# Reading window positions from SBUF, once each, in a one-core graph-network kernel

## The chip, the cores and the metric

The kernel runs on one core of a Trainium2 chip. The metric is the device time of one execution in microseconds (us). The core has five engines that follow their own instruction streams and meet at semaphores: TensorE (PE in the profile), VectorE (DVE), ScalarE (ACT), GpSimd (POOL) and SyncE (SP). SyncE computes nothing here. It loads registers, waits, and issues most of the DMAs; POOL issues the gathers.

## The reference

One layer of a graph network over 12500 nodes with 128 features and 200000 edges, sorted by receiver `dst`:

```python
h = maximum(layernorm(x), 0)
rel_inputs = concatenate([h[src], h[dst], edge_attr], axis=-1)       # 200000 x 384
rel_effects = mlp(rel_inputs, re_w1, re_b1, re_w2, re_b2)            # hidden 256, relu
agg = segment_sum(rel_effects, dst, num_segments=12500)
out = x + mlp(concatenate([h, agg], axis=-1), ea_w1, ea_b1, ea_w2, ea_b2)
```

## The kernel before, in words

A first stage takes the nodes in 25 quads of 4 x 128: layer norm, relu, transposition into hT_all in SBUF, and P = h @ re_w1[0:128] + b1, which SyncE stores in DRAM (P_dram). It also finds, for each group of edges, the receivers relative to the group's first receiver (local).

The second stage goes over the edges in 112 groups of 14 tiles of 128, and in a group over 7 units of two tiles. As receivers are sorted, all receivers of a group lie in a window of 128 nodes that begins at the group's first receiver. For each tile POOL gathers 128 rows of P_dram by sender into P_in, which holds two groups (line 570, 14 gathers a group; it waits for `pre_ok`, VectorE's use of the same buffer two groups earlier). TensorE transposes the edge features (line 1084), ScalarE and VectorE split them into a high and a low part, TensorE multiplies them with the weights and adds the receivers' part by a one-hot matrix, VectorE adds the gathered rows (line 896), ScalarE and VectorE apply the relu and split again (lines 704 and 923), and TensorE sums the unit into the window's 128 rows (lines 1133 and 1134). At a group's end VectorE adds what the window held in DRAM before (line 935, win_out).

A third part, the nodes' second network, runs in the same loop 17 groups later: one tile of 128 nodes per group reads its sums (S_in), passes TensorE from line 1048 to 1072, and is finished by VectorE at line 886 (o_out).

SyncE runs `group_step` once per group, in program order. For group g: the window's position as a register value (line 385), and with it hTw, the window's columns of hT_all (line 393); then row, e_in, col, idx and a tile of zeros (lines 397 to 408), each behind a wait for its buffer. Then, for group g-2, the positions of g-2 and g-1, a wait for win_out, the store of win_out to sums_dram at the one (line 449), a wait until that store has landed, and the load of the next window at the other (line 419). Then S_in for tile g-17 (line 425) and the store of tile g-18 (line 434), behind a wait for VectorE. e_in has two buffers. Steps 4 to 15 and steps 20 to 107 are loops with four steps written out in the body; the others are written out. `Step` holds a step's number within the body (`k`) and the loop's counter (`turn`).

The position is read in `window` by `value_load`, straight from `dst` in DRAM, three times a step:

```python
return sp.value_load(dst[edge_slice(g, 1)].rearrange("(o n) -> o n", o=1), min_val=0, max_val=N - 1)
```

`either` reads a flag, a word in SBUF, in the same way on every engine (line 307), and takes the windowed path described here where no receiver lies outside its window.

Of the kernel before, what the change touches and what calls it, by code (L numbers as in the profile page):

```python
# [5 lines left out]
def bass_gnn_preln_layer_kernel(nc, x, src, dst, edge_attr, re_w1, re_b1, re_w2, re_b2,  # L6
# [19 lines left out]
    bf16, i32 = mybir.dt.bfloat16, mybir.dt.int32  # L26
# [5 lines left out]
    N, D = x.shape  # L32
# [17 lines left out]
    GE = TG * L  # L50
    NG = -(-E // GE)
    TAIL0 = E - GE
# [24 lines left out]
    with ctx:  # L77
        def sb(name, shape, dt=f32):
            return ctx.enter_context(nc.sbuf_tensor(name, shape, dt))

        def sem(name):
            return ctx.enter_context(nc.semaphore(name))
# [22 lines left out]
        ones = sb("ones", [L, L])  # L105
        zeros = sb("zeros", [L, AW])
        flag = sb("flag", [L, 1], i32)


        x_all = sb("x_all", [L, NT, D])  # L110
# [6 lines left out]
        class Lay:  # L117
# [23 lines left out]
        first = early(1)  # L141
# [67 lines left out]
        o_out = sb("o_out", [L, 2, D])  # L209

        names = """c2_in w1a_in b1_in weights_in ident0 consts zeroed dst_in first_ok lead_ok local_ok range_ok outside_ok
            faults_ok flag_ps flag_ok tail_masked row_ok local_st x_pad x_rest_in whi_ok wlo_ok fills iota_ok
            stat_ok agg_ok std_ok rstd_ok shift_ok h_ok hT_ps hT_ok hT_kept0 hT_kept1 hT_kept2 hT_kept3 x_biased P_ps P_ok P_st0 P_st1 P_st2 P_st3
            e_in0 e_in1 col_in0 col_in1 row_in0 row_in1 idx_in0 idx_in1 idx_in2 idx_in3 hTw_in0 hTw_in1
            zero_st0 zero_st1 zero_st2 zero_st3
# [5 lines left out]
        s = type("Sems", (), {n: sem(n) for n in names})  # L221
# [54 lines left out]
        def run(eng, n, step, unroll=1, loops=()):  # L276


            k = 0
            for a, b in (*loops, (n, n)):  # L280
                while k < a:
                    step(Step(k))
                    k += 1
                if b > a:
                    assert (b - a) % unroll == 0 and b <= n
                    with eng.Fori(0, (b - a) // unroll) as turn:
                        for at in range(unroll):
                            step(Step(a + at, turn, unroll, (b - a) // unroll))
                    k = b

        def rounded(a, b, unroll):

            return (a, a + max(0, b - a) // unroll * unroll)
# [19 lines left out]
        with nc.Block() as block:  # L313

            @block.sync
            def _(sp):
                def load_x(c):
                    t0, t1 = XQ[c] * QUAD, min(XQ[c + 1] * QUAD, FULL)
                    sp.dma_start(x_all[:, t0:t1, :], x_rows[:, t0:t1, :]).then_inc(x_in[c], 16)
# [3 lines left out]
                sp.dma_start(recv[NG - 1:NG, :], dst[TAIL0:E].rearrange("(g e) -> g e", e=GE)).then_inc(s.dst_in, 16)  # L323
                for c in range(1, NXC):
                    load_x(c)

                sp.wait_ge(s.x_pad, 1)
                sp.dma_start(x_all[0:REST, FULL, :], x[FULL * L:N, :]).then_inc(s.x_rest_in, 16)
# [36 lines left out]
                def edge_slice(g, size):  # L365

                    if g.turn is None:
                        e0 = TAIL0 if g.k == NG - 1 else g.k * GE
                        return slice(e0, e0 + size)
                    assert g.last < NG - 1  # L370
                    return bass.ds(g.i * GE, size)
# [8 lines left out]
                load_idx(Step(1))  # L380
                run(sp, NQ + 1, node_step, 4, [rounded(2, 10, 4), rounded(11, NQ, 4)])

                def window(g):

                    return sp.value_load(dst[edge_slice(g, 1)].rearrange("(o n) -> o n", o=1), min_val=0, max_val=N - 1)  # L385

                def load_group(g):
                    b = g.k % 2
                    node = window(g)
                    if g.least(2):  # L390
                        sp.wait_ge(s.Qw_ps, g.i - 1)
                        apart(sp)
                    sp.dma_start(hTw[:, b, :], hT_all[:, bass.ds(node, WIN)]).then_inc(hTw_sem[b], 16)  # L393
                    if g.least(2):
                        sp.wait_ge(s.dist_ok, PAIRS * (g.i - 1))
                        apart(sp)
                    sp.dma_start(row[:, b, :], local_row_dram[bass.ds(g.i, 1), :].rearrange("o e -> (o e)").partition_broadcast(L)).then_inc(row_sem[b], 16)
                    if g.least(2):
                        sp.wait_ge(s.eT_ps, PAIRS * (g.i - 1))
                        apart(sp)  # L400
                    sp.dma_start(e_in[:, b, :, :], edge_attr[edge_slice(g, GE), :].rearrange("(p t) d -> p t d", t=TG)).then_inc(e_sem[b], 16)
                    if g.least(2):
                        sp.wait_ge(s.oh_ok, PAIRS * (g.i - 1))
                        apart(sp)
                    sp.dma_start(col[:, b, :], local_dram[bass.ds(g.i, 1), :].rearrange("o (p t) -> (o p) t", t=TG)).then_inc(col_sem[b], 16)

                def zero_tile(t):
                    sp.dma_start(sums_dram[t.span(L), :], zeros[:, :]).then_inc(zero_sem[t.k % 4], 16)

                def load_window(g, node, tiles):  # L410

                    if g.least(1):
                        sp.wait_ge(s.win_st, 16 * g.i)
                    for t in tiles:
                        if t.within(NZ):
                            sp.wait_ge(zero_sem[t.k % 4], 16 * t.uses(4))
                    if g.turn is not None:
                        apart(sp)
                    sp.dma_start(win[:, :], sums_dram[bass.ds(node, WIN), :]).then_inc(s.win_in, 16)
# [16 lines left out]
                def group_step(g):  # L436
                    if g.within(NG):
                        load_group(g)
                    if g.back(-2).within(NG):
                        load_idx(g.back(-2))  # L440
                    if g.back(-4).within(NZ):
                        zero_tile(g.back(-4))
                    stored = g.back(2)
                    if stored.within(NG):
                        node = window(stored)
                        node_after = window(g.back(1)) if g.back(1).within(NG) else None
                        sp.wait_ge(s.win_ok, stored.i + 1)
                        apart(sp)
                        sp.dma_start(sums_dram[bass.ds(node, WIN), :], win_out[:, stored.k % 2, :]).then_inc(s.win_st, 16)
                        if g.back(1).within(NG):  # L450
                            load_window(g.back(1), node_after, [g.back(-1)])
                        elif stored.k == NG - 1:
                            sp.wait_ge(s.win_st, 16 * NG)
                    t = g.back(LAG + 2)
                    if t.within(NTR):
                        load_sums(t)
                    if t.back(1).within(NTR):
                        store_out(t.back(1))

                def windowed():  # L460
                    sp.wait_ge(s.local_st, 32)
                    for b in range(4):
                        sp.wait_ge(hT_kept[b], 16 * ((NQ + 3 - b) // 4))
                    sp.wait_ge(s.zeroed, 1)
                    for t in range(4):
                        zero_tile(Step(t))
                    run(sp, 2, lambda g: (load_window(Step(0), window(Step(0)), [Step(t) for t in range(3)]) if g.k == 1 else None, group_step(g)))
                    loops = [(a - 2, b - 2) for a, b in GROUP_LOOPS]
                    run(sp, NSTEP + 1 - 2, lambda g: group_step(g.back(-2)), 4, loops)

                def general():
# [36 lines left out]
                    run(sp, NTR + 1, node_tile, 2, [rounded(4, NTR - 1, 2)])  # L508

                either(sp, windowed, general)  # L510
                for b in range(2):
                    sp.wait_ge(o_st[b], 16 * ((NTR + 1 - b) // 2))
# [681 lines left out]
```

## Time and profile before

| | |
|---|---|
| median of 3 runs | 2142.72 us (2141.43 to 2145.71) |
| the profiled execution's own time | 2142.28 us |
| its span, first to last instruction | 2140.5 us |
| PE busy | 1890.9 us, 88% |
| PEld (weight loads, beside PE) busy | 1817.6 us, 85% |
| DVE busy | 1758.8 us, 82% |
| POOL busy | 1521.4 us, 71% |
| ACT busy | 1518.8 us, 71% |
| DMA moved | 462.80 MB, mean 216 GB/s |

The profile is that of one execution. Busy times don't count waits, register loads or DMA issues; an engine's sequencer, which does these, stands with a q behind the engine's name (SPq). The chain of waits goes back from the last instruction, at each step to what released it. No engine is busy all the time, so the question is which sequence of waits sets the pace in the edge stage, from about 116 us to the end.

### The profile page before, as it was taken

What the parts mean: (1) busy time and instruction counts of PE and PEld (TensorE: products, weight loads), DVE (VectorE), ACT (ScalarE), POOL (GpSimd) and SP (SyncE); (2) the same over time, 40 slices, a digit from 0 to 9 for tenths busy, and PEclk for the clock granted to TensorE, in tenths of its full rate; (3) what the DMA queues carried; (4) which work ended last, traced back from release to release, by engine and by line L of the source; (5) the groups of instructions that cost most, each with busy time, mean ns of one, the idle gap of its engine ahead of it and who ended that gap; (6) DMA issues with size and microseconds to landing.
All of it is one profiled execution on the core that took longest, in us unless ns stands there. A gap on an engine that the chain in (4) does not pass through costs nothing.

```text
span 2140.5 us, 59898 instructions
## 1 busy us (share of the span) xinstructions
PE 1890.9 (88%) x14932; PEld 1817.6 (85%) x14932; DVE 1758.8 (82%) x3874; ACT 1518.8 (71%) x3792; POOL 1521.4 (71%) x1608
## 2 busy tenths in 40 slices
PE   4768888889899899899899998999899998989998
PEld 3568888888888898899888888888889888989897
DVE  6968888888788888888888888888888888888885
ACT  4657676776777777777777777777777777777774
POOL 2467777777777777777777777777777777677770
PEclk9989999999999999999999999999999999999997
DMA  8777667777777777777777777777777777777772
GB/s 245 255 240 220 215 207 220 210 204 215 220 219 218 216 225 221 218 221 220 220 220 220 220 221 219 220 219 220 219 216 218 220 220 215 210 220 215 222 221 62
DMA packets 257429, 462.80 MB, mean 216 GB/s; under 512 B 72656, under 2 KB 172536, under 8 KB 257384
## 3 DMA queue, kind: packets, MB, share of 16 engines
q1 hardware_dynamic: 181688, 256.34, 38.2%
q0 software_dynamic: 75264, 205.62, 32.9%
q10 hardware_dynamic: 432, 0.33, 0.1%
q8 instruction: 17, 0.28, 0.1%
q14 instruction: 28, 0.23, 0.0%
HBM read 397.39 MB, written 50.83 MB: 209 GB/s over the span
## 4 chain that ended last, share of the span: by engine, by line
SPq 28%; DMA 22%; PE 15%; issue 14%; DVE 11%; POOL 7%; ACT 3%; DVEq 1%; ACTq 0%; POOLq 0%
SPq L385 18%; DMA e_in<-in_edge_attr 10%; POOL area L570 7%; DMA sums_dram<-win_out 5%; DMA S_in<-sums_dram 3%; DVE bank L896 3%; DMA area<-P_dram,idx 2%; PE bank L1084 2%; SPq L393 2%; PE bank L1102 2%; PE bank L1103 1%; DVE hlo L923 1%; PE bank L1105 1%; PE bank L1104 1%; PE bank L1106 1%
## 5 line engine op out<-in xcount | busy, mean ns | idle before, releaser
L570 POOL DMA_INDIRECT area<-P_dram,idx x1568 | 1482.6, 946 | 498.0 <-issue 429.4
L704 ACT ACTIVATE hhi<-bank 128x512 fp32r<-128x512 f32 x784 | 473.0, 603 | 305.7 <-DVE bank L896 217.7
L896 DVE TENSOR_TENSOR bank<-bank,area 128x512 f32<-128x512 f32 x784 | 543.7, 694 | 101.2 <-PE bank L1106 57.5
L923 DVE SCALAR_TENSOR_TENSOR hlo<-bank,hhi 128x512 fp32r<-128x512 f32 x784 | 537.6, 686 | 7.0 <-ACT hhi L704 2.1
L1102 PE MATMUL bank<-whi,ehi 128*128 128x256 f32 x1568 | 513.4, 327 | 7.5 <-DVE hlo L923 7.0
L907 DVE TENSOR_TENSOR elo<-bank,ehi 128x256 fp32r<-128x256 f32 x784 | 329.4, 420 | 211.7 <-ACT ehi L698 208.4
L1133 PE MATMUL bank<-hhi,oh 128*128 128x258 f32 x1568 | 476.2, 324 | 0.0
L1105 PE MATMUL bank<-Qhi,ohT 128*128 128x256 f32 x1568 | 446.5, 285 | 0.0
L1103 PE MATMUL bank<-wlo,ehi 128*128 128x256 f32 x1568 | 446.3, 285 | 0.0
L1104 PE MATMUL bank<-whi,elo 128*128 128x256 f32 x1568 | 443.4, 283 | 0.0
L1106 PE MATMUL bank<-Qlo,ohT 128*128 128x256 f32 x1568 | 440.5, 281 | 0.0
L1134 PE MATMUL bank<-hlo,oh 128*128 128x258 f32 x1568 | 415.8, 285 | 0.0
L668 ACT ACTIVATE dist<-row,minus_part 128x256 f32<-128x256 bf16 x784 | 392.7, 501 | 17.2 <-DMA row<-local_row_dram 17.2
L708 ACT ACTIVATE ohT<-dist,one_col 128x256 fp32r<-128x256 f32 x784 | 395.5, 504 | 0.0
L1084 PE MATMUL bank<-ident,e_in 128*128 128x128 f32 x1568 | 307.0, 278 | 98.4 <-DMA e_in<-in_edge_attr 57.0
L915 DVE TENSOR_TENSOR oh<-bank,col 128x256 fp32r<-128x256 f32 x784 | 325.4, 415 | 0.0
L1102 PEld LDWEIGHTS bank<-whi,ehi 128*128 128x128 f32 x1568 | 301.2, 192 | 21.0 <-issue 17.9
L698 ACT CAST ehi<-bank 128x256 fp32r<-128x256 f32 x784 | 291.2, 371 | 24.9 <-PE bank L1106 17.1
L1133 PEld LDWEIGHTS bank<-hhi,oh 128*128 128x128 f32 x1568 | 302.8, 193 | 2.9
L1134 PEld LDWEIGHTS bank<-hlo,oh 128*128 128x128 f32 x1568 | 302.6, 193 | 2.9
L1103 PEld LDWEIGHTS bank<-wlo,ehi 128*128 128x128 f32 x1568 | 304.0, 194 | 0.0
L1105 PEld LDWEIGHTS bank<-Qhi,ohT 128*128 128x128 f32 x1568 | 302.5, 193 | 0.0
(74 smaller groups left out, 2162.5 us busy)
## 6 DMA issues: line engine op xcount, KB each, us to landing
e_in<-in_edge_attr SPq DMA_DIRECT2D x112, 896.0 KB
row<-local_row_dram SPq DMA_DIRECT2D x112, 448.0 KB, 4.9
area<-P_dram,idx POOLq DMA_INDIRECT x1568
sums_dram<-zeros SPq DMA_DIRECT2D x116, 129.0 KB
win<-sums_dram SPq DMA_DIRECT2D x112, 129.0 KB
sums_dram<-win_out SPq DMA_DIRECT2D x112, 129.0 KB
P_dram<-area SPq DMA_DIRECT2D x25, 512.0 KB, 3.4
S_in<-sums_dram SPq DMA_DIRECT2D x98, 129.0 KB
```

The lines of the kernel that those rows point to most:

```text
L570: nc.gpsimd.indirect_dma_start(out=P_in[:, b, t, :], out_offset=None, in_=P_dram[:, :], in_offset=bass.IndirectOffsetOnAxis(ap=idx[:, g.k ...
L704: nc.scalar.activation(hhi[:, v.k % 2, :, 0:HID], pre[v.k % 2], ACT.Relu).then_inc(s.hi_ok, 1)
L708: nc.scalar.activation(ohT[:, u.k % 2, :, :].rearrange("p t e -> p (t e)"), dist[:, u.k % 2, :], ACT.Relu, bias=one_col[:, 0:1], scale=-1. ...
L896: nc.vector.tensor_tensor(pre[b], pre[b], P_in[:, g.k % 2, 2 * at:2 * at + 2, :], ALU.add).then_inc(s.pre_ok, 1)
L923: nc.vector.scalar_tensor_tensor(hlo[:, b, :, 0:HID], pre[b], 0.0, hhi[:, b, :, 0:HID].bitcast(f32), ALU.max, ALU.subtract).then_inc(s.lo_ ...
L1102: nc.tensor.matmul(o, ehi[:, b, of_tile], whi[:, :], start=True, stop=False)
L1103: nc.tensor.matmul(o, ehi[:, b, of_tile], wlo[:, :], start=False, stop=False)
L1104: nc.tensor.matmul(o, elo[:, b, of_tile], whi[:, :], start=False, stop=False)
L1105: nc.tensor.matmul(o, ohT[:, b, t, :], Qhi[:, g.k % 2, :], start=False, stop=False)
L1106: mm = nc.tensor.matmul(o, ohT[:, b, t, :], Qlo[:, g.k % 2, :], start=False, stop=True)
L1133: nc.tensor.matmul(o, oh[:, b, t, :], hhi[:, b, t, :], start=(at == 0 and t == 0), stop=False)
L1134: mm = nc.tensor.matmul(o, oh[:, b, t, :], hlo[:, b, t, :], start=False, stop=(at == PAIRS - 1 and t == 1))
```

## The change

The first receivers of all 112 groups are put into a new SBUF tile, begins, one row of 112 integers. Two DMAs at the start write it, behind the loads of x: one reads every 1792nd word of `dst`, the other the first receiver of the last group, which begins at TAIL0. `window` loads a register from begins. It keeps what it has loaded in a dictionary by step, loop and counter, for the steps of the same loop body that come up to three steps later, so that a step which needs the position of g-2 or g-1 takes the register loaded before. At the head of a loop's body nothing is kept from ahead of it. SyncE waits for both DMAs (`begins_in`, 32) ahead of the edge stage.

```diff
+        begins = sb("begins", [1, NG], i32)
...
                 for c in range(1, NXC):
                     load_x(c)
+                with nc.allow_non_contiguous_dma(reason="the first receiver of every group"):
+                    sp.dma_start(begins[:, 0:NG - 1], dst[0:(NG - 1) * GE].rearrange("(o g e) -> o g e", o=1, e=GE)[:, :, 0]).then_inc(s.begins_in, 16)
+                    sp.dma_start(begins[:, NG - 1:NG], dst[TAIL0:TAIL0 + 1].rearrange("(o n) -> o n", o=1)).then_inc(s.begins_in, 16)
...
+                windows = {}
+
                 def window(g):
 
-                    return sp.value_load(dst[edge_slice(g, 1)].rearrange("(o n) -> o n", o=1), min_val=0, max_val=N - 1)
+                    key = (g.k, g.turn is None, g.unroll * (g.loops - 1))
+                    if key not in windows:
+                        for old in [w for w in windows if w[1:] != key[1:] or w[0] < g.k - 3]:
+                            del windows[old]
+                        windows[key] = sp.value_load(begins[0:1, bass.ds(g.i, 1)], min_val=0, max_val=N - 1)
+                    return windows[key]
...
                     sp.wait_ge(s.zeroed, 1)
+                    sp.wait_ge(s.begins_in, 32)
                     for t in range(4):
```

The first place where the instructions differ is SyncE's stream in the second loop of the edge stage, at the head of its second step, between the store of a tile (out_x) and the request of hTw. `in_dst_ptr` is the address of `dst`, `in_dst` the word that is read. Before:

```order
L434 DMA out_x<-o_out 128x128
L385 TENSOR_LOAD in_dst_ptr
L385 ISA
L385 REGISTER_ALU
L385 TENSOR_LOAD in_dst
L385 ISA x2
L393 ISA
L393 DMA hTw<-hT_all 128x128
```

After the change, at the same place (line numbers are 10 or 11 higher):

```order
L445 DMA out_x<-o_out 128x128
L395 ISA
L395 TENSOR_LOAD begins
L395 ISA x2
L404 ISA
L404 DMA hTw<-hT_all 128x128
```

Two loads have become one, of a word in SBUF.

The second place is further down in the same step on SyncE, between the request that fills a tile with zeros and the store of win_out. Before:

```order
L408 DMA sums_dram<-zeros 128x258
L385 TENSOR_LOAD in_dst_ptr
L385 REGISTER_ALU
L385 TENSOR_LOAD in_dst
L385 ISA x2
L385 TENSOR_LOAD in_dst_ptr
L385 REGISTER_ALU
L385 TENSOR_LOAD in_dst
L385 ISA x2
L449 ISA
L449 DMA sums_dram<-win_out 128x258
```

After the change:

```order
L419 DMA sums_dram<-zeros 128x258
L460 DMA sums_dram<-win_out 128x258
L424 REGISTER_ALU
L430 ISA
L430 DMA win<-sums_dram 128x258
```

All four loads are gone from this step, and from the third and fourth of the body; in the body's first step two loads of begins stand here.

## Rows read from the trace of the kernel before

**Rows 1.** The page, chain that ended last, share of the span by line.

```profile
SPq L385 18%; DMA e_in<-in_edge_attr 10%; POOL area L570 7%; DMA sums_dram<-win_out 5%; DMA S_in<-sums_dram 3%; DVE bank L896 3%; DMA area<-P_dram,idx 2%; PE bank L1084 2%; SPq L393 2%; PE bank L1102 2%; PE bank L1103 1%; DVE hlo L923 1%; P
```

**Rows 2.** Line 570: ns min/median/max, start of the first and last in us.

```profile
L570 POOL DMA_INDIRECT area<-P_dram,idx x1568: 940/946/1098, 116.3 to 2086.9; - x196
```

**Rows 3.** Timeline, POOL: start us, duration us, what, idle before and its releaser.

```profile
117.71 0.95 POOL L570 DMA_INDIRECT area<-P_dram,idx  x1 [0.30 <-issue]
...
292.67 0.95 POOL L570 DMA_INDIRECT area<-P_dram,idx  x1 [0.30 <-issue]
...
1522.77 0.95 POOL L570 DMA_INDIRECT area<-P_dram,idx  x1 [0.30 <-issue]
...
2086.89 0.94 POOL L570 DMA_INDIRECT area<-P_dram,idx  x1 [0.30 <-issue]
```

**Rows 4.** Waits of POOL, 1520 to 2090 us: total us, times, longest us.

```profile
POOL area L570 <- DVE bank L896: 28.8, 64, 2.0
```

**Rows 5.** Timeline, SyncE's queue, line 434 near both ends of the loop.

```profile
493.97 0.36 SPq L434 DMA_DIRECT2D out_x<-o_out  x1
...
2082.94 0.34 SPq L434 DMA_DIRECT2D out_x<-o_out  x1
```

**Rows 6.** Timeline, VectorE: the 71st and the last of line 896.

```profile
298.73 0.69 DVE L896 TENSOR_TENSOR bank<-bank,area 128x512 f32<-128x512 f32 x1
...
2112.99 0.69 DVE L896 TENSOR_TENSOR bank<-bank,area 128x512 f32<-128x512 f32 x1
```

**Rows 7.** Waits of VectorE, 200 to 420 us.

```profile
DVE bank L896 <- DMA area<-P_dram,idx: 31.3, 13, 3.7
```

**Rows 8.** Chain in order of time, 1050 to 1070 us: start us, us, what.

```profile
1050.68 0.36 SPq L434
...
1051.18 1.11 SPq L385
...
1052.52 0.62 SPq L385
...
1055.10 7.76 DMA e_in<-in_edge_attr
...
1068.23 0.36 SPq L434
```

**Rows 9.** Chain in order of time, 1014 to 1034 us.

```profile
1020.45 4.08 SPq L385
...
1024.64 0.80 SPq L385
...
1025.73 1.20 SPq L385
...
1027.03 0.62 SPq L385
...
1031.59 2.39 DMA S_in<-sums_dram
```

**Rows 10.** Line 385: ns min/median/max, start of the first and last.

```profile
L385 SPq TENSOR_LOAD <-in_dst_ptr x336: 983/1218/4196, 115.8 to 2114.3; - x168
L385 SPq TENSOR_LOAD <-in_dst x336: 609/630/1917, 117.7 to 2115.5; - x168
```

**Rows 11.** Line 307, SyncE's load of the flag.

```profile
L307 SPq TENSOR_LOAD <-flag x1: 1060/1060/1060, 111.6 to 111.6; - x1
```

**Rows 12.** Waits of SyncE's queue, whole span: line 302 is the wait's helper.

```profile
SPq L302 <- DVE win_out L935: 21.3, 13, 3.8
```

**Rows 13.** Timelines of SyncE's queue and of ScalarE in the first stage.

```profile
37.32 0.47 SPq L337 DMA_DIRECT2D c<-in_L_gnn_ea_b  x1
...
41.47 0.58 ACT L647 COPY e_in<-bank 128x512 f32<-128x512 f32 x1 [0.29 <-DMA hT_all<-e_in]
```

**Rows 14.** Chain in order of time, after the last line 896.

```profile
2116.78 2.21 DMA sums_dram<-win_out
...
2119.08 2.07 DMA S_in<-sums_dram
```

More of the change, by code:

```diff
@@ L211, in bass_gnn_preln_layer_kernel @@
         names = """c2_in w1a_in b1_in weights_in ident0 consts zeroed dst_in first_ok lead_ok local_ok range_ok outside_ok
-            faults_ok flag_ps flag_ok tail_masked row_ok local_st x_pad x_rest_in whi_ok wlo_ok fills iota_ok
+            faults_ok flag_ps flag_ok tail_masked row_ok local_st x_pad x_rest_in whi_ok wlo_ok fills iota_ok begins_in
             stat_ok agg_ok std_ok rstd_ok shift_ok h_ok hT_ps hT_ok hT_kept0 hT_kept1 hT_kept2 hT_kept3 x_biased P_ps P_ok P_st0 P_st1 P_st2 P_st3
```

## The prediction, made before the changed kernel ran

> **What bounds the kernel now.** I read the page's chain of waits first. Its largest share is not an engine that computes: 18% of the chain is line 385 on SyncE's own queue, the register loads of `window` [rows 1]. That says where time passes on one path, not what is won by taking it away, so I looked next for the engine with the least room. It is POOL: its 1568 gathers last 0.946 us each, from 116.3 to 2086.9 us [rows 2]. From the second gather (117.71) to the 1126th (1522.77) there are 1124 steps, 1405.06 us, 1.250 us per gather, with the same 0.30 us between two of them [rows 3]. Fourteen of these make 17.50 us per group of edges. Nothing in this change touches that, so it is a floor: 116.30, 1.41 to the second gather, 1566 x 1.250 = 1957.5, and 0.94 for the last one give 2076.2 us as the earliest end of the gathers. The trace has 2086.89 + 0.94 = 2087.83 [rows 3]. So POOL loses only 11.6 us in all, and all of it after 1520 us, where it waits up to 2.0 us at a time for line 896, which must have read a buffer before it is filled again [rows 4].
>
> The other engines do not keep this pace. Line 434 stores a tile once per group; from 493.97 to 2082.94 us it does so 89 times more, 17.85 us per group [rows 5], 0.35 us over the gathers' 17.50. Early on, line 896 follows its gathers closely: the 141st and 142nd gathers belong to the 71st unit of two edge tiles, the second ends at 292.67 + 0.95 = 293.62, and the 71st line 896 starts at 298.73, 5.1 us later; in that stretch VectorE waits for gathers by name, 31.3 us in 13 waits [rows 3, 6, 7]. The last line 896 starts at 2112.99, 25.2 us after the last gather [rows 3, 6]. The account closes: 20.1 us of added lag and 11.6 us of POOL's waits are 31.7 us, and 89 x 0.35 is 31. Once VectorE is so far behind that both buffers of P_in are full, the lag stops growing and becomes POOL's wait.
>
> What holds the others at 17.85 is a loop through SyncE. One turn of it stands in the chain [rows 8]: store of a tile at 1050.68, the two register loads from 1051.18 to 1053.14 (1.11 and 0.62 us and what lies between), then the wait, address and issue steps until e_in is asked for at 1055.10, its 7.76 us in flight, and through TensorE's transposes, ScalarE and VectorE to the next store at 1068.23. That is 17.55 us, with 1.96 us of loads. A second path leaves the same store [rows 9]: past the head's pair and the six DMA issues it runs through two more pairs, from 1020.45 to 1025.43 (its pointer load, behind the six issues, took 4.08 us) and from 1025.73 to 1027.65, to the window's store and the S_in request at 1031.59, which lands 2.39 us later and releases TensorE.
>
> **What the change removes.** Before, each of three values per step costs SyncE a load of a pointer and a load of the value, both from DRAM: medians 1.22 and 0.63 us [rows 10]. The change leaves one load from SBUF at the head of each step; the two values for the window are already in registers, except in the first of four steps in the loop, which loads three. What such a load costs is not in the loop of before. The nearest row is the flag, a word of SBUF that SyncE loads into a register: 1.06 us [rows 11]. Its bounds are the least value load, 0.61 us, and the slowest pointer load, 4.20 us [rows 10]. I take 1.06, because it is the same instruction on the same memory, and add 0.09 for the address step and gaps. The 1.96 us become 1.15, and the turn 17.55 - 0.81 = 16.7 us. That is under 17.50, so the gathers become the bound, by 0.8 us per group.
>
> The Trainium skill, on the page DMA: Bandwidth & Descriptors, section Latency and other measured facts, gives a floor of about 600 ns for such a register load. The value loads reach it (0.61 us) but the flag does not (1.06) [rows 10, 11]; by the page's figure the turn would be an estimated 16.3 us, and by the row 16.7, and the end of the kernel is the gathers' either way.
>
> The S_in path loses more: 4.98 and 1.92 us of its loads go in three of four steps, and 0.8 at the head. It cannot all come back, since the store of a window must wait for line 935's sum. That sum was late only 13 times in 112 groups, 21.3 us together [rows 12], so some of the freed time turns into that wait; it comes before S_in, which is then still several us earlier than now. In the first of four steps, two loads at 1.15, the first perhaps at the 4.08 of the row behind six issues, leave this path no worse than before.
>
> **What the change adds.** Two DMAs on SyncE's queue behind the x loads, and a wait that ends long before it is reached. One such strided load with 4-byte pieces, the ea biases at line 337, took SyncE 0.47 us to issue [rows 13]. So the first hT copy out, and the copies behind it, move back by about 1 us. ScalarE waited 0.29 us for the first of them [rows 13], so a delay here is felt at once, but only by a stage in which VectorE is the busy one. I take nothing; up to 2 us if the issues queue behind the x loads.
>
> **The sum.** The gathers end at 2076.2 us. The last line 896 follows with the early lag, 5.1 us: 2081.3. From it to the end of the span nothing of the change lies on the path: the last window's store at 2116.78, the S_in request at 2119.08, and then two node tiles one after the other [rows 14]; 2140.5 - 2112.99 = 27.5 us. Span 2108.8, 31.7 less. The profiled execution took 2142.28 us, 1.8 over its span, and the median of the three runs is 2142.72, 0.4 over that. So 2108.8 + 1.8 + 0.4 = 2111 us.
>
> **Rivals.** (a) The loop through SyncE stays the bound. For it: the margin is only 0.8 us, the mean turn is 17.85 and not the 17.55 of the row, and e_in's flight may lengthen. Against: up to 420 us VectorE waits for gathers, with the same e_in traffic [rows 7]. If the turn only falls to 17.6 to 17.7, the lag grows by 0.1 to 0.2 us x 89, 9 to 18 us, without reaching POOL: 2120 to 2129 us. (b) Slower: the load from SBUF costs more than the pair from DRAM. It decides at 1.96 us. If at the head of a step it takes the 4.08 us of the load behind six issues, the turn grows by 2.2 us, 89 x 2.2 = 196: about 2340 us. Against it: only one DMA issue stands ahead of the head load, and the flag's row is half the deciding value. (c) No difference: the loads are hidden behind another wait of the same length, such as line 935's sum or the transfer of the window's store, 2139 to 2147 us. Against it stands that both paths above contain the loads with no wait beside them. That the change would not do what it says is excluded by the order of instructions: the pairs are gone.
>
> **How the numbers follow.** Gathers as the bound, 2106 to 2117 us: 0.74. Rival (a), 2117 to 2130: 0.17. (c): 0.05. (b): 0.03; 0.01 for something still faster. The predicted time is the first case's, 2111. The range starts at 2105: with no lag at all left it would be 2111 - 5.1, and 1 us for the spread of runs. It ends at 2128, which takes in most of (a) and the 2 us of the start. A difference of 0.2%, about 4 us, is what a measurement of this kernel can tell from none. Faster 0.92, same 0.05, slower 0.03.
>
> **What would show it.** In the changed profile: POOL's gaps all 0.30 us, the last gather ending near 2076; line 896 about 5 us behind its gathers to the end, with waits for gathers named throughout; line 434 every 17.50 us; head loads of about 1.06 us; line 385's successor small in the chain and POOL large. A steady growth of the lag means (a); a head load over 1.96 us means (b). If the gathers end at 2076 and the time is still over 2125, my tail of 27.5 us is wrong.

## The result, and the profile after

The changed kernel takes 2108.83 us (median of 10 runs, 2107.87 to 2110.87); the kernel before took 2144.84 us beside it (10 runs, 2134.59 to 2152.73). The ratio is 0.9835, 95% interval 0.9817 to 0.9854: 36 us, or 1.65%, faster. The forecast was 2111 us.

| | before | after |
|---|---|---|
| profiled execution | 2142.28 us | 2109.81 us |
| its span | 2140.5 us | 2108.0 us |
| first gather starts | 116.30 us | 116.73 us |
| last gather ends | 2087.83 us | 2077.12 us |
| last add of gathered rows starts (line 896, now 908) | 2112.99 us | 2080.74 us |
| from there to the end | 27.5 us | 27.3 us |
| DMA moved | 462.80 MB | 462.79 MB |

On the page after, the chain of waits by line begins like this, where line 385 stood before [rows 1]:

```profile
POOL area L582 30%; DMA area<-P_dram,idx 14%; PE bank L1114 3%; DMA e_in<-in_edge_attr 3%; PE bank L1118 2%; PE bank L1115 2%; PE bank L1117 2%; PE bank L1116 2%; DVE bank L908 2%; DVE hlo L935 2%; PE bank L1145 2%; PE bank L1146 2%; PE bank L1096 2%; DVE oh L927 1%; SPq L320 1%
```

The gathers and their landings are now 44% of it, and the register loads no longer appear among the large entries. The gathers themselves (line 582, columns as in [rows 2]) are as long as they were, and POOL's waits after the change (total us, times, longest us) are:

```profile
L582 POOL DMA_INDIRECT area<-P_dram,idx x1568: 942/946/1098, 116.7 to 2076.2; - x196
```

```profile
POOL area L582 <- issue: 435.4, 1429, 0.3
POOL area L582 <- DVE bank L908: 42.0, 138, 0.3
```

No gap is longer than 0.3 us, where before single ones reached 2.0 [rows 4]. From 118.13 us, the second gather, to the last one POOL never waits longer than that. The store of a tile, line 445, that answers to [rows 5]:

```profile
489.58 0.36 SPq L445 DMA_DIRECT2D out_x<-o_out  x1
...
2048.49 0.34 SPq L445 DMA_DIRECT2D out_x<-o_out  x1
```

These are 89 groups apart, (2048.49 - 489.58) / 89 = 17.52 us per group, against 17.85 before and 17.50 for fourteen gathers. VectorE's wait for gathers runs through the whole execution instead of mostly the first fifth, and its last line 908 starts 2080.74 - 2077.12 = 3.6 us after the last gather's end (25.2 before, [rows 3, 6]). First the wait after the change, then the timeline's last gather and last line 908:

```profile
DVE bank L908 <- DMA area<-P_dram,idx: 152.2, 102, 3.3
```

```profile
2076.18 0.94 POOL L582 DMA_INDIRECT area<-P_dram,idx  x1 [0.30 <-issue]
...
2080.74 0.70 DVE L908 TENSOR_TENSOR bank<-bank,area 128x512 f32<-128x512 f32 x1 [1.02 <-DMA area<-P_dram,idx]
```

SyncE's loads of a position (ns min/median/max, as [rows 10]) and what its queue waits for (as [rows 12]):

```profile
L395 SPq TENSOR_LOAD <-begins x166: 263/268/617, 116.3 to 2048.9; - x166
```

```profile
SPq L303 <- DVE win_out L947: 446.9, 112, 8.4
SPq L303 <- DVE o_out L898: 326.2, 97, 8.5
```

A load takes 0.27 us, a quarter of the 1.06 us that the flag's had taken. SyncE has become a queue that waits: for the window's sum in each of the 112 groups, 4.0 us on average, where before it came too late for that sum in all but 13.

For the experiments I use one more number of the trace: the time from the store of a tile to the request of e_in in the next step, between the issue rows of lines 434 and 401, as a mean over the 90 steps 21 to 110. It is 4.44 us before and 2.80 us after. I call it the head's time.

### The profile page after: what moved, and what is told of

The parts are those of the page before. It is cut to its first block, busy times and chain, and to the rows that moved or that the text cites. A ratio compares the mean times of both kernels' runs of the same rounds, so it can differ in the third digit from the quotient of the medians.

```text
span 2108.0 us, 58711 instructions
## 1 busy us (share of the span) xinstructions
PE 1897.3 (90%) x14932; PEld 1821.2 (86%) x14932; DVE 1760.6 (84%) x3874; ACT 1517.7 (72%) x3792; POOL 1521.7 (72%) x1608
## 2 busy tenths in 40 slices
DMA packets 257544, 462.79 MB, mean 220 GB/s; under 512 B 72772, under 2 KB 172652, under 8 KB 257500
## 4 chain that ended last, share of the span: by engine, by line
POOL 30%; PE 23%; DMA 17%; issue 15%; DVE 10%; SPq 3%; ACT 1%; POOLq 1%; DVEq 0%; ACTq 0%
POOL area L582 30%; DMA area<-P_dram,idx 14%; PE bank L1114 3%; DMA e_in<-in_edge_attr 3%; PE bank L1118 2%; PE bank L1115 2%; PE bank L1117 2%; PE bank L1116 2%; DVE bank L908 2%; DVE hlo L935 2%; PE bank L1145 2%; PE bank L1146 2%; PE bank L1096 2%; DVE oh L927 1%; SPq L320 1%
## 5 line engine op out<-in xcount | busy, mean ns | idle before, releaser
L1118 PE MATMUL bank<-Qlo,ohT 128*128 128x256 f32 x1568 | 445.7, 284 | 0.0
L1096 PEld LDWEIGHTS bank<-ident,e_in 128*128 128x128 f32 x1568 | 190.5, 141 | 136.6 <-DVE elo L919 117.9
L1118 PEld LDWEIGHTS bank<-Qlo,ohT 128*128 128x128 f32 x1568 | 301.2, 192 | 0.0
```

Of the source, the lines that this page charges most:

```text
L1096: mm = nc.tensor.transpose(eT_bank[u.k % 2][:, t * L:(t + 1) * L], e_in[:, g.k % 2, 2 * at + t, :], ident[:, :])
L1118: mm = nc.tensor.matmul(o, ohT[:, b, t, :], Qlo[:, g.k % 2, :], start=False, stop=True)
```

## Experiments

The theory is that of the prediction. Before, a turn through SyncE's store, head load and e_in set the pace (17.85 us a group); after, the gathers do (17.50 us), and what SyncE saves beyond that is not seen. The first three kernels ask which part of the change does it.

**Kept values, but loaded from DRAM.** Edit to the changed kernel:

```diff
-                        windows[key] = sp.value_load(begins[0:1, bass.ds(g.i, 1)], min_val=0, max_val=N - 1)
+                        windows[key] = sp.value_load(dst[edge_slice(g, 1)].rearrange("(o n) -> o n", o=1), min_val=0, max_val=N - 1)
```

> The caching alone: one position per step is kept as in the changed kernel, but it is loaded from dst in DRAM, a pointer load and a value load (1.96 us with the gaps at the head of a step before, 0.32 to 0.35 us from SBUF now). Theory (the turn store -> head load -> e_in -> next store was the bound before, the gathers are now): the head keeps its 1.96 us, so the turn stays near the 17.55 to 17.85 us of before, less the delays that the second path gave it; line 434 every 17.5 to 17.65 us, 2111 to 2124 us. Rival 1 (the number of loads and SyncE's total time in them count): four of six us of loads are gone, 2109 as the change. Rival 2 (any load from DRAM in the step slows it): 2140.

Measured: 2147.91 us against 2168.83 for the kernel before beside it, ratio 0.9915 (0.9888 to 0.9941). The store to e_in request time is 4.50 us and the period of line 445 is (2085.81 - 493.80) / 89 = 17.89 us. That missed the range I gave (17.5 to 17.65, 2111 to 2124) on the slow side. I had put the turn near the one of 17.55 us that the prediction shows; the mean turn is longer. This kernel and the one beside it ran on a chip where the kernel before is slower than in the first trace, while the gathers' pace is the same (2109.60 us, the next kernel but one). So keeping the values is worth 21 of 59 us here, about a third, and two thirds need a shorter head load. What the second path was worth shows in TensorE's waits between 480 and 2040 us, first of the kernel before on the same chip (its trace is that of the last experiment), then of this one:

```profile
PE bank L1048 <- DMA S_in<-sums_dram: 92.0, 64, 4.7
PE bank L1084 <- DMA e_in<-in_edge_attr: 45.8, 43, 2.5
```

```profile
PE bank L1096 <- DMA e_in<-in_edge_attr: 62.8, 47, 2.7
PE bank L1060 <- DMA S_in<-sums_dram: 32.0, 19, 3.2
```

The waits for S_in fall by almost two thirds and those for e_in grow.

**Only the head load from SBUF, the other two from DRAM in every step.** Edits to the changed kernel: `window` as before, without the dictionary, and

```diff
-                    node = window(g)
+                    node = sp.value_load(begins[0:1, bass.ds(g.i, 1)], min_val=0, max_val=N - 1)
```

> Only the load at the head of each step comes from begins in SBUF; the two positions for the window are loaded from dst in DRAM in every step as before, nothing is kept. The reverse of keeping the value from DRAM, which left line 434's period at 17.89 us. Theory (the e_in request waits for the head load, and that turn, 13.4 us plus the time from the store to the e_in request, is what bound): 2.8 + 13.4 = 16.2 us is under the gathers' 17.5, and the second path with its two pairs left has two steps for its way, so it hides nearly all: 2109 to 2116 us. Rival (both paths bound equally, so one part alone gives a fraction): 2125 to 2150.

Measured: 2110.17 us against 2170.15, ratio 0.9716 (0.9671 to 0.9762). The time from store to e_in request is 3.07 us. So this one load brings the kernel to the gathers' pace, with four of the six DRAM loads of a step still in place. TensorE still waits 40.7 us for S_in between 480 and 2040 us, but the period is the gathers' all the same, 17.51 us. The load from SBUF itself is slower here than in the change, where it took 0.27 us (columns as in [rows 10]):

```profile
L393 SPq TENSOR_LOAD <-begins x112: 274/472/697, 117.3 to 2049.9; - x112
```

Here SyncE also loads from DRAM in between; whether that is what makes the load from SBUF longer was not tried.

**Every load from SBUF, none kept.** Edit to the changed kernel:

```diff
-                    key = (g.k, g.turn is None, g.unroll * (g.loops - 1))
...
-                    return windows[key]
+                    return sp.value_load(begins[0:1, bass.ds(g.i, 1)], min_val=0, max_val=N - 1)
```

> The place alone: every position is loaded from begins in SBUF, three times a step, nothing is kept. Theory: the head load is as short as in the change; the two further loads (about 0.65 us each with their checks) lie ahead of the wait for line 947's sum, where SyncE now idles 446.9 us in 112 waits, 4.0 us each: 2109 us, within 3 us of the change. Rival (keeping the values matters): 1.3 us more per step in three of four steps, 2109 + 84 x 1.3 = 2218 if nothing hides it, anything over 2115 speaks for it.

Measured: 2109.60 us against 2168.83, ratio 0.9732 (0.9686 to 0.9778). Keeping the values adds nothing once they come from SBUF: the extra loads end in SyncE's wait for the window's sum, which falls from 446.9 to 346.7 us.

**Are the gathers the floor?** One fill of a spare 128 x 1024 tile on POOL is put ahead of each group's gathers, in the kernel before and in the changed one:

```diff
+                        if g.least(1):
+                            pool.wait_ge(s.spare_ok, g.i)
+                            apart(pool)
+                        nc.gpsimd.memset(spare[:, :], 0.0).then_inc(s.spare_ok, 1)
                         for u in range(PAIRS):
```

> The kernel before with one extra fill of 128 x 1024 words on POOL ahead of each group's gathers, about 1.1 to 1.4 us (estimated from the fill of 128 x 384 at 0.42 us). Theory: the gathers then need about 18.7 us per group, more than the 17.85 of SyncE's turn, so POOL is the bound and SyncE's loads cost nothing: 2109 + 112 x 1.2 = 2243 us (2230 to 2260), POOL without waits for line 896, and the same time as the changed kernel with the same fill, within 5 us. Rival (SyncE's loads add to the time whatever else binds): 34 us over the other, about 2277.

> The changed kernel with the same extra fill on POOL. Theory: the gathers are its floor, so each us on POOL adds in full: 2109 + 112 x the fill with its issue (1.1 to 1.4 us) = 2232 to 2266 us, within 5 us of the kernel before with the same fill. Rival (something else binds now, with POOL beside it): less than half of that is added, under 2180.

Measured: 2202.02 us for the kernel before with the fill and 2201.29 us for the changed one, beside 2168.83 for the kernel before (ratios 1.016, 1.0112 to 1.0208, and 1.0153, 1.0105 to 1.0201). The difference between the two kernels, 59 us on this chip, has gone. The fill was shorter on the path than I had estimated: its row has 971 ns, but the store's period in the changed kernel goes from 17.52 to 18.34 us, 0.82 us a group, and 112 x 0.82 = 92 us is what the time rose; both times lie under the ranges I gave for that reason. POOL's waits in the kernel before with the fill have the form of the changed kernel:

```profile
POOL area L575 <- issue: 435.2, 1478, 0.3
...
POOL area L575 <- DVE bank L901: 26.9, 90, 0.3
```

With POOL at 18.3 us a group, SyncE's slow loads cost nothing. The fill lifts the floor only just over the 18.24 us that the kernel before takes on this chip (last experiment).

**How much room has the turn, and does the place matter?** To the changed kernel I add loads of the same word whose value nobody uses, two or four at the head of each step, or four behind the requests for idx:

```diff
                     node = window(g)
+                    for _ in range(2):
+                        sp.value_load(begins[0:1, bass.ds(g.i, 1)], min_val=0, max_val=N - 1)
```

> The changed kernel with two more loads of the same word from begins at the head of each step, ahead of hTw and e_in, about 0.6 us each with their checks, 1.25 us. Theory: the turn through e_in is now about 16.0 us (2.80 from the store to the e_in request, 7.54 in flight, 0.25, 5.4 to the next store), so 17.25 is still under the gathers' 17.5: 2109 to 2114 us, e_in's slack at TensorE mostly gone. Rival (SyncE's time counts from the first us): 2109 + 91 x 1.25 = 2223.

> The same with four more loads at the head, about 2.5 us. Theory: the turn is 18.5 us and over the gathers' pace; line 434 every 18.3 to 18.6 us, about 91 x 1.0 us more, less what two groups of gathers in P_in absorb at the start and give back at the end: 2109 + 90 = 2199 us (2170 to 2215), POOL waiting for line 908 again. Rival (the time in front of e_in is not on a binding path): 2109.

> The same four more loads (2.5 us), but behind the e_in, col and idx requests and ahead of the wait for line 947's sum. Theory: that wait, 4.0 us per step, takes them up: 2109 to 2112 us, and the wait falls to about 1.5 us per step. Rival (SyncE's total time counts, wherever it stands): the same as with four at the head.

Measured, beside 2156.23 us for the kernel before: two at the head 2108.61 us (ratio 0.9794, 0.9747 to 0.984), four at the head 2204.47 us (1.0259, 1.0183 to 1.0335), four behind 2108.01 us (0.9791, 0.9744 to 0.9837). The same four loads cost 96 us at one place and nothing at the other. With two at the head TensorE waits for e_in 73 times, and still no time is lost; with four, POOL waits for line 896's successor up to 2.4 us at a time. (TensorE then also waits for hTw, 30.2 us between 480 and 2040 us; its request stands behind the same loads.) First TensorE with two, then POOL with four:

```profile
PE bank L1098 <- DMA e_in<-in_edge_attr: 86.5, 73, 5.5
```

```profile
POOL area L584 <- issue: 406.8, 1293, 1.7
POOL area L584 <- DVE bank L910: 138.3, 274, 2.4
```

Four loads behind the requests take 225 us off SyncE's wait for the window's sum, which stands at 221.6 us then, 2.0 us a step where I had expected 1.5.

The kernels so far, and the last experiment's. The second column of times is SyncE's step from the store of a tile to the request of S_in, which stands near the step's end (line 425), as a mean over the same 90 steps:

| kernel | store to e_in request, us | store to S_in request, us | period of the store, us | period minus the head's time |
|---|---|---|---|---|
| before | 4.44 | 16.65 | 17.85 | 13.41 |
| before, once more (last experiment) | 4.49 | 17.04 | 18.24 | 13.75 |
| kept, from DRAM | 4.50 | 15.73 | 17.89 | 13.39 |
| four loads at the head | 5.00 | 15.61 | 18.52 | 13.52 |
| two loads at the head | 3.90 | 14.49 | 17.51 | 13.61 |
| head load from SBUF | 3.07 | 15.67 | 17.51 | 14.44 |
| the change | 2.80 | 13.59 | 17.52 | 14.72 |

With the values kept from DRAM and with four loads at the head, the period is the head's time plus 13.4 to 13.5 us. In the last three it stays at the gathers' 17.5, whatever the head takes. By these two the turn and the gathers meet at a head of about 17.5 - 13.5 = 4.0 us, so the change leaves an estimated 1.2 us unused.

The kernel before is held by more than that turn. Its step on SyncE is nearly as long as the period, and between 480 and 2070 us the store waits for VectorE's tile in only 48 of 89 groups:

```profile
SPq L302 <- DVE o_out L886: 52.2, 48, 3.1
```

In the other groups SyncE itself comes last, as far as the profile shows. Rows two, three and six of the table are from one chip. From the second to the third the S_in request comes 1.31 us earlier at the same head, and the period falls by 0.35 us. From the third to the sixth only the head gets shorter, and the period falls by 0.38 us, to the gathers' pace. So two paths held the kernel before, close together, and the head load lies on both; that is why moving it alone was enough.

**What stands behind the gathers?** From the third group on, only the first of the two gathers of each unit is made, in the changed kernel and in the kernel before; the second tile adds stale rows, so part of the sums is left out.

```diff
-                            for t in (2 * u, 2 * u + 1):
+                            nc.gpsimd.indirect_dma_start(
+                                out=P_in[:, b, 2 * u, :], out_offset=None, in_=P_dram[:, :],
...
+                            if g.turn is None and g.k < 2:
                                 nc.gpsimd.indirect_dma_start(
...
-                        dve.wait_ge(gathered[g.k % 2][at], 32 * g.uses(2))
+                        dve.wait_ge(gathered[g.k % 2][at], 16 * g.uses(2))
```

> The changed kernel with only the first of the two gathers of each unit from the third group on (the second tile adds stale rows), so POOL needs 8.75 us per group. It shows what stands behind the gathers. Theory: the turn through e_in, about 16.0 us, or less where e_in's flight is shorter without half of the gathers' traffic: line 445 every 15.0 to 16.2 us, groups ahead of the node tiles at about 14.5; 2109 - 91 x 1.5 - 17 x 3 = 1920 us (1850 to 1960). Rival (engines bind close behind): TensorE or VectorE near full, 17 us per group, 2050 or more.

> The kernel before with the same half of the gathers left out. Theory: from group 20 on it was not the gathers that bound it, so the steps there stay near 17.85 us (17.0 to 17.9, e_in's flight may shorten); only the groups ahead of them and POOL's waits at the end gain: 2142 - 17 x 3 - 11 = 2080 us (2000 to 2090). The difference to the changed kernel without these gathers is then what SyncE's loads cost where nothing hides them, 91 x 1.64 = 150 us (110 to 180), against the 34 that the change gave. Rival (the loads cost 34 us in both settings): 1920 + 34.

Measured, beside 2170.92 us: 1954.46 us for the changed kernel (ratio 0.9016, 0.8946 to 0.9085) and 2089.92 us for the kernel before (0.9641, 0.9552 to 0.9729). Without the gathers' floor the change is worth 135 us. The period is 16.03 us in the first, as I had expected of the turn through e_in, but for another reason. Its busy time from 480 to 1880 us:

```profile
480.00:1880.00 1400.00, 1399.20 (x11621) 1377.95 (x11621) 1299.45 (x2797) 1150.88 (x2884) 579.13 (x612) 1.00 0.62 185
```

TensorE (first column after the length) is busy for 1399.20 of 1400 us, and it waits for e_in only 3 times in the whole run. So the next bound behind the gathers is TensorE as it runs here (the profile models the ends of matmuls, so this is not TensorE at its peak), and the number I gave for the turn fitted by chance. The kernel before has a period of 17.38 us here, with a head of 4.42; its turn is 0.45 us shorter than with all gathers. e_in's flight, from its request to the last of its semaphore's events, is 7.06 us on average over the same steps, against 7.48 with all gathers, which would be 0.42 of it. Less traffic is the likely reason, but TensorE's granted clock was also higher (1.00 of full speed against 0.98 to 0.99 between 480 and 2040 us), and the two were not tried apart.

**The price of a load from SBUF.** SyncE loads the flag three times in a row in `either`:

```diff
             eng.wait_ge(s.flag_ok, 1)
+            if eng is nc.sync:
+                for _ in range(2):
+                    eng.value_load(flag[0:1, 0:1], min_val=0, max_val=4 * NG)
```

> The changed kernel with SyncE loading the flag, a word of SBUF, three times in a row. It asks why the flag's load took 1.06 us and a load of begins 0.27. Theory A (the first such load of a queue is slow, whatever the word): the second and third take about 0.27 us, and the first load of begins behind them too (0.62 before). Theory B (that word or that moment is slow, by its place or by traffic): all three take about 1 us. Time 2109 either way.

Measured: 2109.77 us, in one run. The three loads, the first two in one row and the third with the line of the original:

```profile
L310 SPq TENSOR_LOAD <-flag x2: 927/996/1064, 113.1 to 114.5; - x2
```

```profile
L311 SPq TENSOR_LOAD <-flag x1: 269/269/269, 115.8 to 115.8; - x1
```

1.06, 0.93 and 0.27 us for the same word. It is not the word's place, and it is not only the first load of the queue either, so neither theory holds as I put it. That the moment or its traffic slowed the first two is not excluded. In the changed kernel's trace the one load of the flag takes 0.97 to 1.21 us on each of the five engines that make it, from 106.6 to 114.2 us. (The 0.62 us that the expectation gives to the first load of begins is the slowest of all 166; the first took 0.38.) What made the first two slow stays open.

**The kernel before once more.**

> The kernel before without any edit, once more with a profile, on whatever chip this is. Its medians beside the runs so far were 2143, 2169, 2156 and 2171 us, those of kernels at the gathers' pace 2108 to 2110 on the same chips. Theory: what differs is the time of the register loads from DRAM (pointer 1.22 and value 0.63 us median in the first trace), so that where the time is over 2143 the time from the store to the e_in request is over 4.44 us or the period of the store longer by the same; a median of 2156 would be 0.15 us per group. Rival: e_in's flight (7.48) differs and the loads don't.

Measured: 2166.16 us, 2170.15 beside it (ratio 0.9981, 0.9942 to 1.002). In its profile the store's period is (2117.00 - 494.02) / 89 = 18.24 us, 0.39 over the first trace, but the head takes 4.49 us, only 0.05 more, and e_in's flight, taken from request to the last of its semaphore's events as a mean over the same steps, 7.55 against 7.48. Neither explanation carries 0.39 us. SyncE's step does: its S_in request comes 17.04 us after the store against 16.65, and 0.30 us of that lies between the window's store and the load of the next window, which waits until that store has landed (3.11 against 2.81 us). TensorE's waits for S_in between 480 and 2040 us are 92.0 us here and 74.5 in the first trace, those for e_in 45.8 and 46.5. So the difference goes with a slower landing on the second path; that this causes it was not tried apart, and why the landing took longer stays open. The kernel before takes 2143 to 2171 us on different chips, while all kernels at the gathers' pace take 2108 to 2110.

## Why the prediction was right, and where it was not

**The floor.** I put the earliest end of the gathers at 2076.2 us; it was 2077.12, of which 0.43 us is a later first gather. Two kernels with a longer POOL, equal to within 0.7 us, show that this is the bound, and half of the gathers less shows that it is the first one reached.

**The lag.** I took the early lag of 5.1 us for the last line 896; it was 3.6. The 27.5 us from there to the end came out as 27.3. Together these two take 1.7 us off, and the later end of the gathers gives 0.9 back: the span is 0.8 us under my 2108.8. The rest of the way from 2111 to 2108.83 is the median of the runs, which lies 1.0 us under the profiled execution where I had added 0.4.

**The turn.** The loop from a tile's store through the head load and e_in was named rightly: the head load alone, moved to SBUF, gives the whole gain, and loads added at that place cost time where loads behind it don't. But the prediction gave the whole 17.85 us to it. The second path, SyncE's step through the other two pairs, held nearly as closely: keeping the values, which shortens only that one, gave about a third of the gain on the chip where it was tried. That the second path "loses more" was true of SyncE's time and says little of the gain, since with a short head load both DRAM pairs can stay in it.

**The step that failed** is the price of the load: "I take 1.06, because it is the same instruction on the same memory". It is 0.27 us, below even the 0.61 us that I had set as the lower bound, and the head went from 4.44 to 2.80 us, by 1.64 where I had 0.81. The time is right in spite of it, since either value puts the turn under 17.5 us, but with less room than I wrote: my 0.8 us came from a single turn of 17.55. From the mean of 17.85 a saving of 0.81 leaves 0.46 us, and from the 18.24 of the last experiment 0.07. That so wrong a price did no harm was in part luck. The load perhaps behind six DMA issues, which I feared might take 4.08 us, never took over 0.62 in 166 loads. The Trainium skill's floor of about 600 ns (DMA: Bandwidth & Descriptors, Latency and other measured facts) does not hold for these loads; the measured 0.27 us decides.

**What the change adds.** I said that its two DMAs might queue behind the x loads. In the changed kernel's trace (columns as in [rows 10]) the first of them takes 3.74 us of SyncE's time:

```profile
L328 SPq DMA_DIRECT2D begins<-in_dst x1: 3737/3737/3737, 31.3 to 31.3; - x1
L329 SPq DMA_DIRECT2D begins<-in_dst x1: 440/440/440, 35.1 to 35.1; - x1
```

The request at that place, the last load of x, took 3.69 us before too, at line 328 of the old kernel, so the wait moved from one request to the other. I took nothing for the start. The first gather starts at 116.30, 116.88 and 116.24 us in the traces of the kernel before (twice) and its variant with half of the gathers, 116.5 on average. In nine traces of kernels with the two DMAs and without the fill on POOL it starts at 116.48 to 118.13 us, 117.3 on average. So the DMAs cost about 0.8 us at the start, within the 2 us that I had allowed.

**The rivals.** (a) would show as a growing lag: it is 4.0 us at group 10, 4.1 at group 60 and 3.6 at the last add. My argument against it was weak: up to 420 us no tile is stored yet (the first one at 436.84 us), so the loop in question does not run there. (b) is excluded by the 0.27 us. (c) was half right: SyncE's freed time did turn into the wait for the window's sum, 446.9 us of it, but that wait does not lie on the path.

## What to carry to other kernels

When an engine that only issues work heads the chain of waits, look for the engine that has the least room and compute its floor: what the change can give is the distance to that floor, here 0.35 us a group in the first trace, and not the 1.64 us that was saved. A load at the head of an issuing queue, in front of the request of the longest transfer, counts in full once the turn through that transfer is the bound (four loads), and not while another floor lies above it (two loads). The same load behind the requests counts nothing as long as the queue waits there anyway. So a value that the queue needs at its head belongs in SBUF ahead of time. A price taken from a single row of another place should be tried by itself where the forecast depends on it.

## What the hardware showed that I had not expected

A register load of a word in SBUF took 0.27 us in the steady part of the changed kernel, also right behind six DMA requests, while the pointer load from DRAM at that place had taken up to 4.2 us [rows 10]. But the same load took 0.47 us (median) in the kernel whose SyncE also loads from DRAM, and the first loads of the flag took 1.06 and 0.93 us. And TensorE, with half of the gathers gone, was busy for 99.9% of a stretch of 1400 us at 16.03 us a group. So shorter gathers could give up to another 1.5 us a group, or an estimated 1.2 where the turn through e_in stays as it is.
